# Adding two expert results to a resident sum: vector instructions replaced by accumulating transfers

## The chip, the core and the metric

The kernel runs on one core of one Trainium2 chip. Such a core has a matrix engine (TensorE, PE in the rows), a vector engine (DVE), a scalar engine (ACT), a general engine (POOL), an engine that only issues transfers (SP), and 16 DMA engines that move bytes between the chip's memory (HBM) and the core's own memory (SBUF, 128 partitions). Transfers can be issued from SP's, ACT's and POOL's queues. The metric is the device time of one execution in microseconds, as the median of several.

## The reference

4,096 tokens of 128 numbers go through a random-feature layer with a residual and a layer norm, then attention in 16 independent batches of 256 tokens, then a mixture of 8 experts of which each token uses its best two, and a last layer norm:

```python
x = _layernorm(x + _L0_attn_ref(x, ...))
h = x + attention(layer_norm(x, ln1_w, ln1_b), ...)        # 16 batches x 256 tokens, 16 heads
ffn = h + moe_ff(layer_norm(h, ln2_w, ln2_b), ...)         # 8 experts, top 2
return _layernorm(x + ffn)
# moe_ff, per token t:  out = sum over its two experts e of  we * (gelu(t @ w1[e] + b1[e]) @ w2[e] + b2[e])
```

So the last step for each token is: base (`x + h`) plus first expert's result plus second expert's result, and a layer norm over 128 numbers. The attention has no mask and no positions, so the order of the tokens within a batch is free.

## The kernel before, in words

Every engine has its own hand-written program, and semaphores order them. There are three stages.

The first stage (up to about 427 us) is a software pipeline over the 16 batches (`run_bodies`). For each batch it leaves `x + h` in `base_all`, an SBUF tensor of 128 partitions by 32 tiles by 128 numbers (`base`, L553 to L556, on POOL), and scatters one row per token and chosen expert into `sorted_dram`, so that the rows of one expert lie together. Each row carries in its last column the row of `result_dram` to which its result will go; `result_row` (L517, L580) counts these rows.

The second stage (427 to 615 us) runs over 71 tiles of 128 sorted rows (`run_tiles`). SP loads the tile and the expert's weights (L473, L466), PE, ACT and DVE compute the expert, and POOL scatters the 128 gated results to `result_dram` (`put`, L613 to L621). The first results of all tokens are the first 4,096 rows of `result_dram`, the second results the next 4,096. Four result buffers take turns.

The third stage (from 615 us) works on 8 chunks of 4 tiles (CT = 4, CHUNKS = 8). SP waits until all results are stored (L480) and then loads 16 transfers of 256 KB, for each chunk the first and the second results, into two SBUF tensors (L486). For each chunk POOL adds the first results to `base_all` (L629), DVE adds the second (L1413, `last_sum`), DVE takes mean and variance (L1418, L1422, `last_moments`), ACT forms 1/std by a logarithm and an exponential (L1053, L1055), DVE forms the shift (L1427, `last_shifts`), ACT writes the normalised rows (L1047, `last_norm`), and SP stores the chunk (L490). ACT's program takes the logarithm and exponential of chunk c before the normalisation of chunk c-1; DVE's program runs in the order sum(c), shift(c-1), moments(c).

```python
            for c in range(CHUNKS):
                tiles = slice(c * CT, (c + 1) * CT)
                for which, dst in enumerate((first_all, second_all)):
                    sp.dma_start(dst[:, tiles, :], r_v[which][:, tiles, :]).then_inc(results_back[c], 16)
```

Token (tile t, partition p) is row 128 t + p of the input, the output and of each half of `result_dram`. A partition's 4 rows of a chunk therefore lie apart in HBM, and each contiguous run is one row of 128 numbers, 512 bytes.

Of the kernel before, what the change touches and what calls it, by code (L numbers as in the profile page):

```python
# [29 lines left out]
ACT = mybir.ActivationFunctionType  # L30
# [138 lines left out]
def build(nc, x, x_t, w_in_t, xis, proj, ln1_w, ln1_b, ln2_w, ln2_b, w_qkv, b_qkv, w_o, b_o, w_gate,  # L169
          w1_b1, w2, b2, out):  # L170
    ctx = ExitStack()
    with ctx:
# [111 lines left out]
        first_all = probs[:].rearrange("p a t (s d) -> p (a t s) d", d=D)  # L284
        second_all = x1_all
# [86 lines left out]
        results_back = [sem(f"results_back{c}") for c in range(CHUNKS)]  # L372
        add1, add2, last_stats, last_aggr = sem("add1"), sem("add2"), sem("last_stats"), sem("last_aggr")
# [5 lines left out]
        x_v = x.rearrange("(t p) d -> p t d", p=P)  # L379
        out_v = out.rearrange("(t p) d -> p t d", p=P)  # L380
# [3 lines left out]


        @block.sync
        def _(sp):
# [9 lines left out]
            def load_x(tiles, loaded):  # L397
                sp.dma_start(xt_all[:, tiles.start * P:tiles.stop * P], x_t[:, tiles.start * P:tiles.stop * P]).then_inc(loaded, 16)
                sp.dma_start(x1_all[:, tiles, :], x_v[:, tiles, :]).then_inc(loaded, 16)
# [79 lines left out]
            for p in range(PUT):  # L479
                sp.wait_ge(result_stored[p], 16 * ((MOE_TILES + PUT - 1 - p) // PUT))  # L480

            r_v = result_dram[0:TOPK * TOKENS, :].rearrange("(s t p) d -> s p t d", s=TOPK, p=P)
            for c in range(CHUNKS):
                tiles = slice(c * CT, (c + 1) * CT)
                for which, dst in enumerate((first_all, second_all)):
                    sp.dma_start(dst[:, tiles, :], r_v[which][:, tiles, :]).then_inc(results_back[c], 16)  # L486
            for c in range(CHUNKS):
                tiles = slice(c * CT, (c + 1) * CT)
                sp.wait_ge(last_done, c + 1)
                sp.dma_start(out_v[:, tiles, :], first_all[:, tiles, :]).then_inc(out_stored, 16)  # L490
# [4 lines left out]
        def _(pool):  # L495
# [21 lines left out]
            pool.iota(result_row[:], pattern=[[P, TB], [TOKENS, TOPK]], base=0, channel_multiplier=1, **iota).then_inc(pool_consts, 1)  # L517
# [54 lines left out]
            def copy_rows(body):  # L572
# [7 lines left out]
                pool.tensor_scalar(result_row[:], result_row[:], float(SEQ), None, ALU.add).then_inc(counted_row, 1)  # L580
# [310 lines left out]
        def _(a):  # L891
# [151 lines left out]
            def last_norm(c):  # L1043

                a.wait_ge(last_shift, c + 1)
                for t in range(CT):
                    last = a.activation(first_all[:, c * CT + t, :], base_all[:, c * CT + t, :], ACT.Identity,  # L1047
                                        bias=chunk_shift[:, c % 2, t:t + 1], scale=chunk_rstd[:, c % 2, t:t + 1])
                last.then_inc(last_done, 1)
# [12 lines left out]
        def _(v):  # L1062
# [367 lines left out]
            last_sum(0)  # L1430
            last_moments(0)
            for c in range(1, CHUNKS):
                last_sum(c)
                last_shifts(c - 1)
                last_moments(c)
# [30 lines left out]
```

## Time and profile before

| | |
|---|---|
| median of 3 runs (lowest to highest) | 644.33 us (643.87 to 646.21) |
| the profiled execution: its own time | 648.31 us |
| the profiled execution: its span in the trace | 646.5 us |
| busy in the span: PE / DVE / ACT / POOL | 505.0 / 422.7 / 368.1 / 262.5 us |
| last result of the second stage landed | about 614.7 us |
| third stage, from there to the end | about 31.8 us |

The span is the stretch that the trace covers; the execution's own time is 1.8 us more. Durations below are of that one execution, which lies 4.0 us above the median of the runs, so a difference worked out in the span is carried over to the median.

### The profile page before, as it was taken

To read this page: it belongs to the slowest core of one execution; us is meant where nothing else is said; L and a number is where in the kernel's file an instruction comes from. 1 tells how busy PE (TensorE), PEld (TensorE's weight loads), DVE (VectorE), ACT (ScalarE), POOL (GpSimd) and SP (SyncE) were. 2 spreads that over 40 slices of the span, in tenths; PEclk is the share of its full clock that TensorE was granted. 3 is DMA by queue.
4 is the path that set the end of the run, shared out by engine and by line. 5 is a ranking of instruction groups with operands and counts; after the bars stand their busy time and mean duration, and the time that the engine had idled before them with its cause. 6 is when DMAs were issued, how large, how long until landed. Compare 5 with 4: busy or idle time off the path is not lost.

```text
span 646.5 us, 15551 instructions
## 1 busy us (share of the span) xinstructions
PE 505.0 (78%) x3821; PEld 389.1 (60%) x3822; DVE 422.7 (65%) x1454; ACT 368.1 (57%) x985; POOL 262.5 (41%) x386
## 2 busy tenths in 40 slices
PE   4266988899898989989898988338889999899700
PEld 2244766666576666656666655137787787788600
DVE  7445679888988988898898766623333334344366
ACT  3454776667677666767776747124444444444427
POOL 9200025235425523552553344413445454454641
PEclk9969899999999999999999979759989999999955
DMA  3287323312331331233133120045556556556394
GB/s 102 80 245 201 103 50 115 108 58 67 115 88 40 99 110 56 62 114 97 44 87 110 54 66 17 30 116 153 152 158 156 153 161 155 155 156 170 100 256 134
DMA packets 70946, 72.63 MB, mean 112 GB/s; under 512 B 8480, under 2 KB 57248, under 8 KB 70784
## 3 DMA queue, kind: packets, MB, share of 16 engines
q1 hardware_dynamic: 64608, 59.95, 34.5%
q0 software_dynamic: 4544, 9.39, 4.3%
q10 hardware_dynamic: 1760, 2.89, 1.5%
q8 instruction: 15, 0.25, 0.2%
q14 instruction: 19, 0.16, 0.1%
HBM read 47.61 MB, written 24.59 MB: 112 GB/s over the span
## 4 chain that ended last, share of the span: by engine, by line
PE 33%; SPq 17%; DVE 16%; issue 13%; ACT 9%; DMA 7%; POOL 2%; ACTq 1%; DVEq 0%; POOLq 0%
PE bank L701 7%; PE bank L734 7%; PE bank L720 5%; SPq L469 4%; SPq L463 4%; DVE row_max L1157 4%; ACT probs L970 4%; SPq L473 4%; SPq L466 4%; PE bank L672 3%; DVE max_parts L1173 2%; DMA key_pack<-spill 2%; PE bank L709 2%; DMA key_pack<-sorted_dram 2%; DVE stats L1087 2%
## 5 line engine op out<-in xcount | busy, mean ns | idle before, releaser
L1157 DVE TENSOR_REDUCE row_max<-bank 128x2 f32<-128x512 f32 x256 | 170.1, 682 | 44.8 <-PE bank L701 43.6
L970 ACT ACTIVATE probs<-bank 128x512 f32<-128x512 f32 x256 | 147.5, 601 | 18.1 <-PE bank L720 13.9
L1035 ACT ACTIVATE v_ext<-bank,w_ring 128x128 f32<-128x128 f32 x284 | 81.2, 368 | 104.8 <-PE bank L862 104.8
L701 PE MATMUL bank<-key_pack,query_pack 96*128 96x512 f32 x256 | 112.8, 453 | 28.3 <-DMA key_pack<-spill 14.6
L720 PE MATMUL bank<-query_pack,key_pack 128*128 128x256 f32 x512 | 115.6, 313 | 8.0 <-ACT query_pack L956 4.4
L619 POOL DMA_INDIRECT result_dram<-probs,goes_to x71 | 69.4, 977 | 101.2 <-DVE probs L1396 89.9
L588 POOL DMA_INDIRECT sorted_dram<-rows,place_i x64 | 64.3, 1005 | 109.1 <-DVE rows L1250 94.5
L720 PEld LDWEIGHTS bank<-query_pack,key_pack 128*128 128x128 f32 x512 | 89.2, 193 | 25.4 <-ACT probs L970 12.2
L701 PEld LDWEIGHTS bank<-key_pack,query_pack 96*128 96x128 f32 x256 | 48.6, 195 | 61.6 <-DVE row_max L1157 36.7
L870 PE MATMUL bank<-w_sb,v_ext 128*128 x568 | 81.9, 288 | 0.4 <-ACT v_ext L1035 0.4
L1387 DVE TENSOR_SCALAR got_t<-bank,ln_cols 128x128 f32<-128x128 f32 x71 | 29.1, 410 | 79.2 <-PE bank L855 79.2
L862 PE MATMUL bank<-got_t,w_ring 128*128 128x128 f32 x568 | 77.6, 281 | 0.0
L570 POOL TENSOR_TENSOR qk_lo<-qk,qk_hi 128x512 fp32r<-128x512 f32 x16 | 20.4, 1272 | 132.5 <-ACT qk_hi L928 132.5
L870 PEld LDWEIGHTS bank<-w_sb,v_ext 128*128 128x128 f32 x568 | 69.6, 193 | 6.5 <-issue 1.8
L862 PEld LDWEIGHTS bank<-got_t,w_ring 128*128 128x128 f32 x568 | 71.7, 198 | 0.0
L734 PE MATMUL bank<-probs,v_ext 128*32 128x256 f32 x1024 | 69.4, 389 | 1.1 <-ACT probs L970 0.3
L963 ACT ACTIVATE mixed_v<-bank 128x256 f32<-128x256 f32 x64 | 24.5, 383 | 43.3 <-PE bank L734 43.2
L855 PE MATMUL bank<-ident,key_pack 128*128 128x128 f32 x71 | 23.3, 328 | 31.9 <-DMA key_pack<-sorted_dram 30.9
L1393 DVE TENSOR_TENSOR down<-bank,b_sb 128x128 f32<-128x128 f32 x71 | 20.7, 292 | 33.9 <-issue 25.7
L956 ACT ACTIVATE query_pack<-bank 32x256 fp32r<-32x256 f32 x64 | 24.1, 377 | 32.1 <-PE bank L709 24.8
L734 PEld LDWEIGHTS bank<-probs,v_ext 128*32 128x32 f32 x1024 | 26.9, 110 | 23.6 <-ACT probs L970 5.6
L855 PEld LDWEIGHTS bank<-ident,key_pack 128*128 128x128 f32 x71 | 10.1, 142 | 43.2 <-issue 36.3
(157 smaller groups left out, 765.7 us busy)
## 6 DMA issues: line engine op xcount, KB each, us to landing
w_ring<-w_b_dram SPq DMA_DIRECT2D x71, 258.0 KB, 2.7
spill<-qk_hi SPq DMA_DIRECT2D x32, 256.0 KB, 2.3
query_pack<-spill SPq DMA_DIRECT2D x16, 384.0 KB
key_pack<-spill SPq DMA_DIRECT2D x64, 96.0 KB
key_pack<-sorted_dram SPq DMA_DIRECT2D x71, 65.0 KB, 2.1
spill<-qk_lo SPq DMA_DIRECT2D x32, 128.0 KB, 2.0
probs<-result_dram SPq DMA_DIRECT2D x8, 256.0 KB, 5.2
x_all<-result_dram SPq DMA_DIRECT2D x8, 256.0 KB, 5.5
```

Of the source, the lines that this page charges most:

```text
L588: pool.indirect_dma_start(out=sorted_dram, out_offset=bass.IndirectOffsetOnAxis(ap=place_i[:, n:n + 1], axis=0), in_=rows[body.p][:, t, s, ...
L619: pool.indirect_dma_start(out=result_dram, out_offset=bass.IndirectOffsetOnAxis(ap=goes_to[p][:, 0:1], axis=0), in_=gated[p], in_offset=No ...
L701: pe.matmul(score_bank[u % 2][:, :], query_pack[body.p][0:96, g, qt * P:(qt + 1) * P], key_pack[body.p][0:96, h:h + 2, :], start=True, sto ...
L720: last = pe.matmul(exp_bank[j % 2][:, kt * SEQ:(kt + 1) * SEQ], key_pack[p][:, GH * gg + j, kt * P:(kt + 1) * P], query_pack[p][:, gg, :], ...
L734: last = pe.matmul(pv_bank[VW * j:VW * j + VW, 0:SEQ], v_ext[p][:, kt, GH * gg + j, :], probs[:, GH * (gg % 2) + j, kt, :], start=kt == 0, ...
L855: pe.transpose(got_bank[:, 0:P], got[q % GOT][:, 0:D], ident[:]).then_inc(got_turned, 1)
L862: last = pe.matmul(up_bank[q % 2][:, c * P:(c + 1) * P], w1_ring[q % UPW][:, c * P:(c + 1) * P], got_t[q % 2][:], start=True, stop=True)
L870: last = pe.matmul(down_bank[p][:, 0:D], act_t[p][:, c * P:(c + 1) * P], w2_cols[:, c * D:][:, bass.ds(col, D)], start=c == 0, stop=c == H ...
L970: a.activation(probs[:, GH * ((g + 1) % 2) + j, :, :], exp_bank[j % 2][:, :], ACT.Exp, scale=SCALE).then_inc(exp_done, 1)
L1035: last = a.activation(act_t[q % 2][:, c * P:(c + 1) * P], up_bank[q % 2][:, c * P:(c + 1) * P], ACT.Gelu_apprx_tanh, bias=w1_ring[q % UPW] ...
L1157: v.reduce_max(row_max[g % 2][:, qt, 2 * pair:2 * pair + 2], score_bank[u % 2][:, :].rearrange("p (h k) -> p h k", h=2), AX.X).then_inc(sc ...
L1387: v.tensor_scalar(got_t[p][:], got_bank[:, 0:P], ln_cols[:, 2:3], ln_cols[:, 3:4], ALU.mult, ALU.add).then_inc(got_t_done, 1)
```

## The change

The results are no longer loaded into SBUF tensors of their own. POOL itself waits for the stored results and issues 16 transfers from `result_dram` straight into `base_all` with an addition (`accum_op`): first the 8 chunks of first results without a wait between them, then for each chunk, once its first addition has landed, the second results. `last_sum` and POOL's additions are gone; DVE's moments of a chunk wait for its second transfer. SP only stores the output. The normalised rows still go to the space of `probs`.

The assignment of tokens to partitions is changed with it: a partition now holds 2 consecutive tokens of each batch for input and output (runs of 1 KB in HBM), and in `result_dram` partition p's 32 rows are consecutive (16 KB), so a partition's 4 rows of a chunk are one run of 2 KB. `x_t` is rearranged on the host to match, and `result_row` counts accordingly.

```diff
-        first_all = probs[:].rearrange("p a t (s d) -> p (a t s) d", d=D)
-        second_all = x1_all
+        out_all = probs[:].rearrange("p a t (s d) -> p (a t s) d", d=D)
...
-        x_v = x.rearrange("(t p) d -> p t d", p=P)
-        out_v = out.rearrange("(t p) d -> p t d", p=P)
+        x_v = x.rearrange("(b p t) d -> p b t d", p=P, t=TB)
+        out_v = out.rearrange("(b p t) d -> p b t d", p=P, t=TB)
...
+        r_v = result_dram[0:TOPK * TOKENS, :].rearrange("(s p t) d -> s p t d", s=TOPK, p=P)
...
-            for p in range(PUT):
-                sp.wait_ge(result_stored[p], 16 * ((MOE_TILES + PUT - 1 - p) // PUT))
-
-            r_v = result_dram[0:TOPK * TOKENS, :].rearrange("(s t p) d -> s p t d", s=TOPK, p=P)
-            for c in range(CHUNKS):
-                tiles = slice(c * CT, (c + 1) * CT)
-                for which, dst in enumerate((first_all, second_all)):
-                    sp.dma_start(dst[:, tiles, :], r_v[which][:, tiles, :]).then_inc(results_back[c], 16)
...
-            pool.iota(result_row[:], pattern=[[P, TB], [TOKENS, TOPK]], base=0, channel_multiplier=1, **iota).then_inc(pool_consts, 1)
+            pool.iota(result_row[:], pattern=[[1, TB], [TOKENS, TOPK]], base=0, channel_multiplier=TILES, **iota).then_inc(pool_consts, 1)
...
+            pool.wait_ge(base_done, BATCHES)
+            for p in range(PUT):
+                pool.wait_ge(result_stored[p], 16 * ((MOE_TILES + PUT - 1 - p) // PUT))
+
+            def add_results(c, which, added):
+                tiles = slice(c * CT, (c + 1) * CT)
+                pool.dma_start(base_all[:, tiles, :], r_v[which][:, tiles, :], accum_op=ALU.add).then_inc(added[c], 16)
+
             for c in range(CHUNKS):
-                tiles = slice(c * CT, (c + 1) * CT)
-                pool.wait_ge(results_back[c], 32)
-                pool.tensor_tensor(base_all[:, tiles, :], first_all[:, tiles, :], base_all[:, tiles, :], ALU.add).then_inc(add1, 1)
+                add_results(c, 0, first_added)
+            for c in range(CHUNKS):
+                pool.wait_ge(first_added[c], 16)
+                add_results(c, 1, second_added)
...
-            def last_sum(c):
-                tiles = slice(c * CT, (c + 1) * CT)
-                v.wait_ge(results_back[c], 32)
-                v.wait_ge(add1, c + 1)
-                v.tensor_tensor(base_all[:, tiles, :], base_all[:, tiles, :], second_all[:, tiles, :], ALU.add).then_inc(add2, 1)
-
             def last_moments(c):
-                v.wait_ge(add2, c + 1)
+                v.wait_ge(second_added[c], 16)
```

At the end of POOL's program, behind the last scatters (`goes_to` holds the rows to which a tile's results go), POOL stood before with one addition per chunk, each behind a wait for that chunk's loads:

```order
L619 DMA result_dram<-probs,goes_to1 10112x128 [waits gated_done,goes_done]
L617 CAST goes_to2<-key_pack0 128x1 [waits result_stored2,got_loaded6]
L619 DMA result_dram<-probs,goes_to2 10112x128 [waits gated_done,goes_done]
L629 TENSOR_TENSOR base_all<-probs,base_all 128x512 [waits results_back0]
L629 TENSOR_TENSOR base_all<-probs,base_all 128x512 [waits results_back1]
L629 TENSOR_TENSOR base_all<-probs,base_all 128x512 [waits results_back2]
```

In the changed program the same place reads:

```order
L615 DMA result_dram<-probs,goes_to2 10112x128 [waits gated_done,goes_done]
L628 DMA base_all<-result_dram 128x512 [waits result_stored2,result_stored1,result_stored3,result_stored0,base_done]
L628 DMA base_all<-result_dram 128x512 x7
L628 DMA base_all<-result_dram 128x512 [waits first_added0]
L628 DMA base_all<-result_dram 128x512 [waits first_added1]
L628 DMA base_all<-result_dram 128x512 [waits first_added2]
```

POOL's wait for the stored results, which was SP's, now stands ahead of eight transfers in a row, and the second results of chunk 0 come ninth.

On DVE, at the start of the third stage, a chunk began with the sum, and the next chunk's sum stood ahead of the shift:

```order
L1413 TENSOR_TENSOR base_all<-base_all,x_all 128x512 [waits add1,results_back0]
L1418 BN_STATS chunk_stats<-base_all 128x6 [waits add2]
L1418 BN_STATS chunk_stats<-base_all 128x6 x3
L1422 BN_AGGR chunk_mean_var<-chunk_stats 128x2 [waits last_stats]
L1422 BN_AGGR chunk_mean_var<-chunk_stats 128x2 x3
L1413 TENSOR_TENSOR base_all<-base_all,x_all 128x512 [waits add1,results_back1]
L1427 SCALAR_TENSOR_TENSOR chunk_shift<-chunk_mean_var,chunk_rstd 128x4 [waits last_rstd]
```

In the changed program:

```order
L1417 BN_STATS chunk_stats<-base_all 128x6 [waits second_added0]
L1417 BN_STATS chunk_stats<-base_all 128x6 x3
L1421 BN_AGGR chunk_mean_var<-chunk_stats 128x2 [waits last_stats]
L1421 BN_AGGR chunk_mean_var<-chunk_stats 128x2 x3
L1426 SCALAR_TENSOR_TENSOR chunk_shift<-chunk_mean_var,chunk_rstd 128x4 [waits last_rstd]
L1417 BN_STATS chunk_stats<-base_all 128x6 [waits second_added1]
```

The two sums are gone from DVE's row of work, and the moments themselves wait for a transfer.

## Rows read from the trace of the kernel before

**Rows 1.** The page: its span and the busy time of each engine.

```profile
span 646.5 us, 15551 instructions
PE 505.0 (78%) x3821; PEld 389.1 (60%) x3822; DVE 422.7 (65%) x1454; ACT 368.1 (57%) x985; POOL 262.5 (41%) x386
```

**Rows 2.** The chain that ended last, from 611 us: start us, us, what.

```profile
612.41 2.25 DMA result_dram<-probs,goes_to
...
614.80 0.39 SPq L486
...
616.33 4.72 DMA x_all<-result_dram
621.05 0.07 issue
621.12 1.27 POOL base_all L629
...
622.49 0.69 DVE base_all L1413
623.18 1.14 DVE chunk_shift L1427
```

**Rows 3.** Timeline of chunk 0 and on: start us, us, engine, line, out<-in [idle before].

```profile
618.75 1.26 POOL L629 TENSOR_TENSOR base_all<-probs,base_all 128x512 f32<-128x512 f32 x1 [5.36 <-DMA x_all<-result_dram]
...
620.84 0.87 DVE L1418 BATCH_NORM_STATS2 chunk_stats<-base_all 128x6 f32<-128x128 f32 x4
...
622.16 0.30 ACT L1053 ACTIVATE chunk_log<-chunk_mean_var,eps_col 128x4 f32<-128x4 f32 x1 [11.54 <-DVE chunk_mean_var L1422]
...
634.34 0.30 ACT L1053 ACTIVATE chunk_log<-chunk_mean_var,eps_col 128x4 f32<-128x4 f32 x1 [1.41 <-DVE chunk_mean_var L1422]
```

**Rows 4.** Timeline of the last chunks.

```profile
636.18 0.66 DVE L1413 TENSOR_TENSOR base_all<-base_all,x_all 128x512 f32<-128x512 f32 x1
636.32 0.28 ACT L1053 ACTIVATE chunk_log<-chunk_mean_var,eps_col 128x4 f32<-128x4 f32 x1
...
636.63 0.20 ACT L1055 ACTIVATE chunk_rstd<-chunk_log 128x4 f32<-128x4 f32 x1
636.74 1.63 ACT L1047 ACTIVATE probs<-base_all,chunk_shift,chunk_rstd 128x128 f32<-128x128 f32 x4
...
638.28 0.28 ACT L1053 ACTIVATE chunk_log<-chunk_mean_var,eps_col 128x4 f32<-128x4 f32 x1
...
638.90 0.87 DVE L1418 BATCH_NORM_STATS2 chunk_stats<-base_all 128x6 f32<-128x128 f32 x4
...
640.24 0.28 ACT L1053 ACTIVATE chunk_log<-chunk_mean_var,eps_col 128x4 f32<-128x4 f32 x1
...
640.66 3.17 ACT L1047 ACTIVATE probs<-base_all,chunk_shift,chunk_rstd 128x128 f32<-128x128 f32 x8
```

**Rows 5.** L1427 and L1413 on DVE: ns min/median/max, first and last start.

```profile
L1427 DVE SCALAR_TENSOR_TENSOR chunk_shift<-chunk_mean_var,chunk_rstd x8: 149/164/1220, 623.1 to 640.8; 128x4 f32<-128x4 f32 x8
L1413 DVE TENSOR_TENSOR base_all<-base_all,x_all x8: 656/675/1224, 620.1 to 638.1; 128x512 f32<-128x512 f32 x8
```

**Rows 6.** Transfers at 622 to 630 us: DMA rate in 40 slices, packets.

```profile
GB/s 289 289 292 289 287 297 284 292 289 294 289 292 287 294 287 289 294 287 292 284 300 287 294 284 292 289 287 292 289 292 289 292 289 289 294 284 297 282 294 287
DMA packets 4675, 2.32 MB, mean 290 GB/s; under 512 B 143, under 2 KB 4675, under 8 KB 4675
```

**Rows 7.** Transfers at 427 to 437 us: rate in 40 slices, issues with us to landing.

```profile
GB/s 0 0 54 156 56 0 58 91 83 215 388 207 62 119 83 77 91 116 264 396 132 92 171 4 83 116 165 405 289 4 158 104 0 99 33 99 338 355 132 106
...
w_ring<-w_b_dram SPq DMA_DIRECT2D x5, 258.0 KB, 2.7
key_pack<-sorted_dram SPq DMA_DIRECT2D x4, 65.0 KB, 2.2
```

**Rows 8.** The result loads L486 and POOL's transfers L540, L619: ns min/median/max.

```profile
L486 SPq DMA_DIRECT2D probs<-result_dram x8: 388/738/1156, 614.8 to 625.5; - x8
...
DMA to landing us min/median/max: 3.0/5.3/5.7
L540 POOL DMA_DIRECT2D sorted_dram<-pad_rows x7: 540/540/872, 14.3 to 17.9; - x7
...
DMA to landing us min/median/max: 1.9/2.2/2.4
L619 POOL DMA_INDIRECT result_dram<-probs,goes_to x71: 975/977/987, 440.6 to 612.4; - x71
```

**Rows 9.** The stores of the output and the first loads of x: ns, us to landing.

```profile
L490 SPq DMA_DIRECT2D out_dram<-probs x8: 372/372/407, 627.6 to 643.9; - x8
...
L399 SPq DMA_DIRECT2D x_all<-x_dram x3: 433/434/881, 2.6 to 33.1; - x3
...
  POOL xsq L529: 0.6, 1
```

More of the change, by code:

```diff
@@ L370, in build @@
         result_stored = [sem(f"result_stored{p}") for p in range(PUT)]
-        results_back = [sem(f"results_back{c}") for c in range(CHUNKS)]
-        add1, add2, last_stats, last_aggr = sem("add1"), sem("add2"), sem("last_stats"), sem("last_aggr")
+        first_added = [sem(f"first_added{c}") for c in range(CHUNKS)]
+        second_added = [sem(f"second_added{c}") for c in range(CHUNKS)]
+        last_stats, last_aggr = sem("last_stats"), sem("last_aggr")
         last_log, last_rstd, last_done = sem("last_log"), sem("last_rstd"), sem("last_done")
@@ L398, in load_x @@
                 sp.dma_start(xt_all[:, tiles.start * P:tiles.stop * P], x_t[:, tiles.start * P:tiles.stop * P]).then_inc(loaded, 16)
-                sp.dma_start(x1_all[:, tiles, :], x_v[:, tiles, :]).then_inc(loaded, 16)
+                sp.dma_start(x1_all[:, tiles, :].rearrange("p (b t) d -> p b t d", t=TB),
+                             x_v[:, tiles.start // TB:tiles.stop // TB, :, :]).then_inc(loaded, 16)
             load_x(slice(0, FIRST_TILES), loaded_x0)
@@ L489, in _ @@
                 sp.wait_ge(last_done, c + 1)
-                sp.dma_start(out_v[:, tiles, :], first_all[:, tiles, :]).then_inc(out_stored, 16)
+                sp.dma_start(out_v[:, c * CT // TB:(c + 1) * CT // TB, :, :],
+                             out_all[:, tiles, :].rearrange("p (b t) d -> p b t d", t=TB)).then_inc(out_stored, 16)
             sp.wait_ge(out_stored, 16 * CHUNKS)
@@ L579, in copy_rows @@
                 apart(pool, pool_consts, (copied_row, 2 * b + 2))
-                pool.tensor_scalar(result_row[:], result_row[:], float(SEQ), None, ALU.add).then_inc(counted_row, 1)
+                pool.tensor_scalar(result_row[:], result_row[:], float(TB), None, ALU.add).then_inc(counted_row, 1)
             def scatter(body):
@@ L1046, in last_norm @@
                 for t in range(CT):
-                    last = a.activation(first_all[:, c * CT + t, :], base_all[:, c * CT + t, :], ACT.Identity,
+                    last = a.activation(out_all[:, c * CT + t, :], base_all[:, c * CT + t, :], ACT.Identity,
                                         bias=chunk_shift[:, c % 2, t:t + 1], scale=chunk_rstd[:, c % 2, t:t + 1])
@@ L1446 @@
     x = np.asarray(L0_attn_x).reshape(TOKENS, D)
+    x_t = x.reshape(BATCHES, P, TB, D).transpose(3, 0, 2, 1).reshape(D, TOKENS)
     b1_columns = np.asarray(L0_ffn_b1).reshape(EXPERTS, HC, P).transpose(0, 2, 1)
@@ L1449 @@
     given = {
-        "x": x, "x_t": x.T, "w_in_t": np.asarray(L0_attn_input_weights).T, "xis": L0_attn_xis,
+        "x": x, "x_t": x_t, "w_in_t": np.asarray(L0_attn_input_weights).T, "xis": L0_attn_xis,
         "proj": L0_attn_proj_matrix, "ln1_w": L0_ffn_ln1_w, "ln1_b": L0_ffn_ln1_b, "ln2_w": L0_ffn_ln2_w,
```

2 lines of the change are left out of this document (removed).

## The prediction

> **What bounds the kernel now.** I start with the page. Its engine shares [rows 1] describe the whole span and say little here, because the change acts almost only on the last 32 us, where PE does nothing. The chain that ended last [rows 2] shows how that stage begins: the last scatter lands 2.25 us after 612.41, SP issues the first load at 614.80, and from then on the chain runs through the loads, POOL's addition, DVE's addition and DVE's moments. The timeline [rows 3] gives the rhythm. POOL's first addition starts at 618.75, chunk 0's moments at 620.84, its logarithm on ACT at 622.16. From there to the logarithm of chunk 4 at 634.34 are four periods of (634.34 - 622.16)/4 = 3.05 us. The last chunks [rows 4] go faster: the logarithms start at 636.32, 638.28 and 640.24, a period of 1.96 us, in which ACT does 0.28 + 0.20 + 1.63 = 2.1 us of overlapping work without a gap. So 1.96 us per chunk is what ACT (with the loop through DVE) can do when data are there, and 3.05 us is what it does while transfers and POOL's additions are under way. Two things happen then. The transfers run flat at 290 GB/s [rows 6], which is 262,144 B / 290 GB/s = 0.90 us for each of the 16. And DVE's shift, 0.16 us in the median, takes up to 1.22 us, DVE's sum up to 1.22 instead of 0.68 [rows 5], in the stretch in which POOL is adding; in the last three chunks, where POOL is through, neither does.
>
> From the last logarithm at 640.24 to the end of the span at 646.5 are 6.3 us (two normalisations, the store and its landing); from the start of a chunk's moments to its logarithm 622.16 - 620.84 = 1.3 us.
>
> **What is removed.** Eight additions on POOL (1.27 us each) and eight on DVE (0.68 us). In the steady period they cost nothing: at 636.18 DVE's sum of 0.66 us runs beside ACT's logarithm and exponential, for which DVE would wait anyway [rows 4]. What their removal can give back is the slow rhythm of the first chunks: four periods of 3.05 instead of 1.96, 4 x 1.09 = 4.4 us. This needs data to be there in time.
>
> **What is added.** Sixteen transfers from POOL's queue, each of 256 KB, with an addition. The order matters more than the engine. Before, the two loads of chunk 0 were the first two of sixteen. Now its second addition is the ninth, and DVE waits for it. Nothing of DVE's or ACT's last stage can start earlier, since every chunk's second addition stands behind all eight first ones.
>
> With d for the time that one accumulating transfer occupies the DMA engines:
>
> - Transfers start at 614.80 as before. POOL stands behind its own last scatter as SP did, and nothing else is queued behind it.
> - Fixed time from issue to landing: the shortest landing of a result load was 3.0 us [rows 8]; minus 0.9 us of moving, 2.1 us. POOL's plain transfers, 65 KB, landed in 1.9 to 2.4 us [rows 8], the same size. Taken: 2.1.
> - The second addition of chunk 0 lands at 614.8 + 2.1 + 9 d = 616.9 + 9 d.
> - Then 0.1 us to the moments, 1.3 to the first logarithm, 7 periods of 1.96 = 13.7, and 6.3 to the end: **end = 638.3 + 9 d**, as long as d is under 1.96.
> - Above that the transfers set the period, and the end is 616.9 + 16 d + 0.1 + 1.3 + 6.3 = **624.6 + 16 d**.
>
> It breaks even with the span of 646.5 at d = 0.91 us. That is the 0.90 us which a plain 256 KB load takes now: an accumulating transfer that is as fast as today's load changes nothing, because what the faster rhythm gives back (4.4 us) is spent on the later start.
>
> **What d is.** No row shows an accumulating transfer, so it is bounded from both sides by what lies nearest.
>
> - Below: a plain copy of equally long runs. A partition's run is now 2 KB. The expert weights have rows of 2,064 B, and the slices of a quarter of a microsecond in which they move show 388, 396 and 405 GB/s [rows 7]; at 390 GB/s d = 0.67, end 644.3 (-2.2 us). POOL's issuing sets a floor of the same kind: 0.54 us for a plain transfer, 0.98 for a scatter [rows 8]. At 0.98 the end would be 647.1 (+0.6).
> - Middle: the addition in SBUF needs the old value of `base_all` as well as the result, so twice the bytes have to be read for the same bytes written. At twice 0.67, d = 1.34, end 650.4 (+3.9). By landing times, a weight load of 258 KB takes 2.7 us against 2.1 to 2.2 for a tile of 65 KB [rows 7]; 193 KB more in 0.5 to 0.6 us is 0.80 us for 256 KB, doubled 1.6, end 652.7 (+6.2). At today's 290 GB/s, doubled, d = 1.81, end 654.6 (+8.1).
> - Above: nothing overlaps from one transfer to the next, each takes the 3.0 us of a lone load: end 624.6 + 48 = 672.6 (+26).
>
> I take d = 1.5, between 1.34 and 1.6, since the 2 KB rows are the nearest in shape and the double read is the least that the operation needs. End 638.3 + 13.5 = 651.8, **+5.3 us**: chunk 0's logarithm comes at 631.8 instead of 622.16, 9.7 us later, and 4.4 us come back.
>
> The Trainium skill (Collectives: The Full Stack, "The bandwidth ceiling: the fold count and why AG ≠ RS ≠ AR") says of the addition in a DMA engine that the add itself costs nothing and the two source reads do, which halve the rate. No run here shows it yet. Its figure of about 31 GB/s per engine would be 16 x 31 / 2 = 248 GB/s, an estimate from that page: d = 1.06 and an end of 647.8, +1.3 us.
>
> **What is moved or rearranged, at nothing.** Loads of x in runs of 1 KB: one wait of 0.6 us on POOL hangs on them [rows 9], and that wait is all that can go; at most 0.6 us. Stores of the output in runs of 1 KB: the last begins at 643.9 [rows 9] and at best is a few tenths shorter. Scatters whose rows are now 16 KB apart: one leaves every (612.4 - 440.6)/70 = 2.45 us, with four buffers, so a landing would have to grow from 2.25 to over 9 us to be felt; only the last one's landing is on the chain, about 1 us if it grew by half. SP's 16 issues vanish; they ran ahead of the data.
>
> **The rivals.**
>
> *The additions are free and d is that of a copy* (0.67 to 1.2 us), not slower: 644.3 to 649.1 in the span, -2.2 to +2.6 us. For it: longer runs move at 390 instead of 290 GB/s. Against it: the extra read. It decides at d below 1.26, where the loss is under 0.5%. Even here the gain ends at about 2 us, because at 1.96 us per chunk ACT then sets the pace.
>
> *The additions go through the engines poorly*, each row's read, read and write in turn, d of 2 us and more: at 2.5, 664.6 (+18); at 3.0, +26. For it: where a transfer here reads what another wrote, a whole landing of 2.25 us lies between [rows 2], and no row shows such steps in a pipeline. Against it: eight transfers are queued at once, so 16 engines have work from several.
>
> *A real gain* needs d under 0.56, 470 GB/s of results beside as many bytes read from SBUF; no slice of these rows moves that.
>
> **How the numbers follow.** The profiled execution took 648.31 us, 1.8 more than its span; the median of the runs is 644.33. Carried over, +5.3 gives 649.6. About 0.5%, 3.2 us, is what a measurement here can tell from no change. Forecast (d 1.2 to 1.96): 0.42, own range 646.9 to 653.7; copy rate: 0.27; poor: 0.28; gain: 0.03. Of the forecast's share, 0.03 stays within 0.5% (d under 1.26). So faster 0.03, same 0.30, slower 0.67. The range runs from 643.0 (copy rate, nearly all of it) to 668 (d of about 2.8).
>
> **What would show it.** Right: on DVE the moments of chunk 0 start near 630 us; logarithms then come every 1.96 us; the shift takes 0.16 us throughout; transfers into `base_all` land 1.5 us apart; POOL issues eight in a row and then at the pace of landings. Wrong: moments of chunk 0 before 627 (copy rate), or periods over 2 us with ACT waiting on transfers (poor rate). A second stage that grows would mean that the scatters' new spacing costs something I put at nothing.

## The result, and the profile after

The changed kernel takes 651.91 us (median of 4 runs, 649.79 to 653.22), the kernel before 644.97 us beside it (4 runs). The ratio is 1.0096, 95% interval 1.0059 to 1.0133: about 6 us or 1% slower. The profiled execution took 653.16 us and has a span of 651.4.

The chain that ended last, from the last scatter on (start us, us, what), answers [rows 2]:

```profile
610.54 2.25 DMA result_dram<-probs,goes_to
...
613.47 4.58 POOL base_all L628 x5
618.05 12.10 DMA base_all<-result_dram
...
630.17 0.88 DVE chunk_stats L1417 x4
```

The last result lands at 610.54 + 2.25 = 612.79. From there the chain holds nothing but POOL's issues and one wait of 12.1 us for transfers into `base_all`, and DVE starts at 630.17, 17.4 us after the landing. Before, it started its moments 6.2 us after it (612.41 + 2.25 = 614.66, and 620.84 [rows 3]).

The timeline of the same stretch answers [rows 3] and [rows 4]:

```profile
613.47 9.04 POOL L628 DMA_DIRECT2D base_all<-result_dram  x10 [1.96 <-DMA result_dram<-probs,goes_to]
622.77 0.86 POOL L628 DMA_DIRECT2D base_all<-result_dram  x1 [0.25 <-DMA base_all<-result_dram]
...
629.16 0.86 POOL L628 DMA_DIRECT2D base_all<-result_dram  x1 [0.39 <-DMA base_all<-result_dram]
630.17 0.87 DVE L1417 BATCH_NORM_STATS2 chunk_stats<-base_all 128x6 f32<-128x128 f32 x4 [20.67 <-DMA base_all<-result_dram]
...
631.49 0.30 ACT L1058 ACTIVATE chunk_log<-chunk_mean_var,eps_col 128x4 f32<-128x4 f32 x1 [22.74 <-DVE chunk_mean_var L1421]
...
645.24 0.28 ACT L1058 ACTIVATE chunk_log<-chunk_mean_var,eps_col 128x4 f32<-128x4 f32 x1
...
645.66 3.17 ACT L1052 ACTIVATE probs<-base_all,chunk_shift,chunk_rstd 128x128 f32<-128x128 f32 x8
```

Read three things here. POOL issues ten transfers in a row, and then one whenever a first addition has landed: 622.77, 624.03 and so on to 629.16, (629.16 - 622.77)/5 = 1.28 us apart. Chunk 0's moments wait 20.67 us for a transfer. From the first logarithm (631.49) to the last (645.24) are 13.75 us, seven periods of 1.96 without a gap: DVE and ACT now run at their own pace, and all they do is start late.

The shift on DVE, which answers [rows 5] (ns min/median/max, first and last start):

```profile
L1426 DVE SCALAR_TENSOR_TENSOR chunk_shift<-chunk_mean_var,chunk_rstd x8: 161/162/164, 632.1 to 645.8; 128x4 f32<-128x4 f32 x8
```

and the transfers' rate from 615 to 640 us in 40 slices:

```profile
GB/s 49 138 184 164 161 138 151 164 161 151 125 167 197 206 210 203 206 203 200 206 206 197 203 210 206 207 206 200 203 203 206 197 210 206 208 215 213 275 303 85
```

The shift never takes more than 164 ns now. The rate is 125 to 184 GB/s in most of the first seven microseconds, then a flat 200 to 210, until the stores of the output join in at the end.

The page's row of POOL's queue, before (queue, kind: packets, MB, share of 16 engines):

```profile
q0 software_dynamic: 4544, 9.39, 4.3%
```

and after:

```profile
q0 software_dynamic: 6848, 13.58, 8.0%
```

Sixteen transfers added 2,304 packets, 144 each: one for each partition's 2 KB and 16 more. Their share grew by 3.7% of 651.4 us, which is 24 us of all 16 engines or 1.5 us per transfer.

Since the third stage is what the change is about, single profiles are compared by the time from the landing of the last scatter to the end of the span. In the profiles of this study that landing itself came anywhere between 609.6 and 618.3 us, in programs whose first two stages are the same but for the layout. Before, the stage took 646.5 - 614.66 = 31.8 us; after, 651.4 - 612.79 = 38.6 us, 6.8 us more, and the medians differ by 6.9.

### The profile page after: what moved, and what is told of

It reads as the page before. It is cut to its first block, busy times and chain, and to the rows that moved or that the text cites. A ratio compares the mean times of both kernels' runs of the same rounds, so it can differ in the third digit from the quotient of the medians.

```text
span 651.4 us, 15526 instructions
## 1 busy us (share of the span) xinstructions
PE 503.1 (77%) x3821; PEld 386.7 (59%) x3822; DVE 413.6 (63%) x1446; ACT 367.1 (56%) x985; POOL 266.0 (41%) x394
## 3 DMA queue, kind: packets, MB, share of 16 engines
q1 hardware_dynamic: 54368, 55.76, 30.4%
HBM read 47.61 MB, written 24.59 MB: 111 GB/s over the span
## 4 chain that ended last, share of the span: by engine, by line
PE 32%; SPq 18%; DVE 14%; issue 13%; ACT 10%; DMA 8%; POOL 3%; ACTq 1%; DVEq 0%; POOLq 0%
PE bank L739 7%; PE bank L706 7%; PE bank L725 5%; SPq L472 5%; SPq L466 4%; ACT probs L975 4%; DVE row_max L1162 4%; SPq L469 4%; SPq L476 4%; PE bank L677 3%; DVE max_parts L1178 2%; DMA key_pack<-spill 2%; PE bank L714 2%; DMA base_all<-result_dram 2%; ACT probs L1052 2%
## 5 line engine op out<-in xcount | busy, mean ns | idle before, releaser
L975 ACT ACTIVATE probs<-bank 128x512 f32<-128x512 f32 x256 | 147.3, 600 | 17.4 <-PE bank L725 13.2
L860 PE MATMUL bank<-ident,key_pack 128*128 128x128 f32 x71 | 23.1, 325 | 32.0 <-DMA key_pack<-sorted_dram 30.5
L961 ACT ACTIVATE query_pack<-bank 32x256 fp32r<-32x256 f32 x64 | 24.1, 376 | 31.0 <-PE bank L714 24.3
```

Source lines behind the costliest of these rows:

```text
L860: pe.transpose(got_bank[:, 0:P], got[q % GOT][:, 0:D], ident[:]).then_inc(got_turned, 1)
L975: a.activation(probs[:, GH * ((g + 1) % 2) + j, :, :], exp_bank[j % 2][:, :], ACT.Exp, scale=SCALE).then_inc(exp_done, 1)
```

## The experiments

All times in this table are microseconds after the last scatter landed (its start on POOL's timeline plus 2.25), in the profile of each kernel; the last column is the measured ratio to the kernel before. The rows without a ratio, apart from before, rest on a single execution.

| kernel | moments of chunk 0 | first logarithm | last logarithm | stage | ratio [95% interval] |
|---|---|---|---|---|---|
| before | 6.2 | 7.5 | 25.6 | 31.8 | |
| the change | 17.4 | 18.7 | 32.5 | 38.6 | 1.0096 [1.0059, 1.0133] |
| layout alone | 6.0 | 7.4 | 25.4 | 31.6 | 1.0007 [0.9980, 1.0034] |
| plain copies, same queue | 11.7 | 13.0 | 26.7 | 32.9 | |
| first additions alone | 5.2 | 6.5 | 21.2 | 27.3 | |
| interleaved | 12.3 | 13.6 | 29.8 | 36.1 | 1.0056 [1.0030, 1.0082] |
| 512-byte runs | 18.5 | 19.9 | 33.6 | 39.9 | |
| wide first transfers | 15.3 | 16.6 | 30.4 | 36.5 | |
| spaced issues | 19.8 | 21.1 | 34.9 | 41.0 | |
| half and half | 9.3 | 10.6 | 25.1 | 31.3 | 0.9981 [0.9953, 1.0009] |
| one queue | 8.3 | 9.6 | 24.3 | 30.5 | 0.9984 [0.9957, 1.0011] |
| paced loads | 6.4 | 7.7 | 27.1 | 33.2 | 1.0018 [0.9998, 1.0039] |
| wide and paced | 9.0 | 10.3 | 27.4 | 33.6 | 1.0037 [1.0014, 1.0060] |
| two plain chunks | 6.2 | 7.5 | 22.6 | 28.8 | 0.9958 [0.9933, 0.9982] |

**The layout alone.** The change's layout with before's third stage; SP loads, POOL and DVE add.

```diff
+            for c in range(CHUNKS):
+                tiles = slice(c * CT, (c + 1) * CT)
+                for which, dst in enumerate((out_all, second_all)):
+                    sp.dma_start(dst[:, tiles, :], r_v[which][:, tiles, :]).then_inc(results_back[c], 16)
...
-                add_results(c, 0, first_added)
+                pool.tensor_tensor(base_all[:, tiles, :], out_all[:, tiles, :], base_all[:, tiles, :], ALU.add).then_inc(add1, 1)
```

> The change's assignment of tokens to partitions (2 KB runs in the results), with the third stage of before: SP loads, POOL and DVE add. Theory A: the loads run at about 390 instead of 290 GB/s, chunk 0 is ready about 0.5 us earlier, the slow rhythm under POOL's additions ends 1 to 3 us earlier; 1 to 3 us less than before, and a second stage as long as before. Theory D (the new spacing of scattered rows and loads costs something that was put at nothing): slower than before by 1 us or more, in the second stage.

Ratio 1.0007, 0.9980 to 1.0034; the stage is 0.3 us shorter than before, so the layout costs nothing that can be told, as was put down for it. The gain of 1 to 3 us did not come, although the loads are faster: their rate in 40 slices from 614 to 624 us,

```profile
GB/s 0 0 0 16 74 139 336 287 377 328 295 287 303 320 295 336 361 361 369 311 328 336 303 344 361 320 352 385 377 377 410 369 402 393 393 369 410 377 410 402
```

and DVE's sums:

```profile
L1416 DVE TENSOR_TENSOR base_all<-base_all,x_all x8: 657/658/1767, 619.2 to 637.1; 128x512 f32<-128x512 f32 x8
```

Where before had a flat 290 GB/s [rows 6], this has 287 to 377 and then up to 410. But with data there earlier POOL adds without pause (seven additions in 10.07 us). One of DVE's sums takes 1.77 us, and DVE's shift takes 1.1 to 1.2 us until POOL's last addition ends at 630.1, and 0.16 after it:

```profile
620.03 10.07 POOL L632 TENSOR_TENSOR base_all<-probs,base_all 128x512 f32<-128x512 f32 x7 [0.97 <-DMA x_all<-result_dram]
...
629.01 1.11 DVE L1430 SCALAR_TENSOR_TENSOR chunk_shift<-chunk_mean_var,chunk_rstd 128x4 f32<-128x4 f32 x1
...
631.92 0.16 DVE L1430 SCALAR_TENSOR_TENSOR chunk_shift<-chunk_mean_var,chunk_rstd 128x4 f32<-128x4 f32 x1
```

The slow rhythm of before's first chunks goes with POOL and DVE working at once, and faster loads do not cure it.

**The addition alone.** The same transfers on the same queue, copying; both additions are left out.

```diff
-                pool.dma_start(base_all[:, tiles, :], r_v[which][:, tiles, :], accum_op=ALU.add).then_inc(added[c], 16)
+                pool.dma_start(base_all[:, tiles, :], r_v[which][:, tiles, :]).then_inc(added[c], 16)
```

> The 16 transfers keep their queue, order, sizes and waits, but copy instead of adding (the results overwrite the base and each other, so the additions are left out). Theory A (the read of the old value costs the second half of the time): a transfer takes 0.7 to 1.0 us, the latter by POOL's issuing; chunk 0's moments start about 11.5 us after the last store has landed instead of 17.4, and the stage takes about 33 us. Theory C (POOL's issuing of the transfers, or its queue, sets the pace, not the addition): moments of chunk 0 start at 17 us as in the change, transfers 1.3 us apart, stage 38 to 39 us.

The stage is 32.9 us, as theory A had it, and moments start at 11.7 instead of 17.4. Its chain, its rate from 609 to 629 us, and its row of POOL's queue:

```profile
613.77 4.31 POOL base_all L628 x8
618.08 6.64 DMA base_all<-result_dram
```

```profile
GB/s 8 123 0 57 74 0 98 33 0 0 0 0 131 303 344 328 320 287 205 254 279 311 303 328 361 385 393 369 320 328 393 393 377 369 303 352 361 213 66 16
```

```profile
q0 software_dynamic: 5824, 13.58, 6.2%
```

The rate is mostly 300 to 393 GB/s, with a dip to 205, where the adding ones stay at 200 to 210. In packet time it is (6.2 - 4.3)% of 646.0 us, 12.3 us or 0.77 us per transfer, against 1.5: over the whole train the addition doubles the time of the engines, at the same queue, order and size. In the steady part the factor is less, some 350 GB/s against 204, or 1.7.

The packets also differ, 80 per transfer instead of 144, as if a copy put two partitions' runs in one packet and an addition did not. The size of the packets is not what halves the rate: copies in runs of 512 bytes moved at 290 GB/s before [rows 6], and additions in runs of 8 KB at about 205 (wide first transfers, below).

The start can be divided, too. Of the change's 11.2 us of later start, 5.5 are there with copies in the same order (11.7 against 6.2); the addition brings the other 5.7.

**The order alone: first additions only.** The second results are left out of the sum.

```diff
             for c in range(CHUNKS):
                 add_results(c, 0, first_added)
-            for c in range(CHUNKS):
-                pool.wait_ge(first_added[c], 16)
-                add_results(c, 1, second_added)
...
-                v.wait_ge(second_added[c], 16)
+                v.wait_ge(first_added[c], 16)
```

> Only the 8 accumulating transfers of the first results; the second results are left out of the sum, and DVE's moments of a chunk wait for its first addition. Theory A (what hurts is that a chunk's last addition is ninth to sixteenth in line): chunk 0's moments start about 5 us after the last store has landed, all chunks follow at ACT's 1.96 us, stage about 26 to 27 us, 12 less than the change, 5 less than before. Theory C (POOL's issues set the pace, about 1 us each): the same start, the same 1.96. If the stage is longer than 29 us, an accumulating transfer costs more than 1.96 us when it is alone, and the order is not the cause.

27.3 us, moments at 5.2, near enough to theory A:

```profile
612.03 7.26 POOL L628 DMA_DIRECT2D base_all<-result_dram  x8 [1.96 <-DMA result_dram<-probs,goes_to]
...
616.53 0.88 DVE L1414 BATCH_NORM_STATS2 chunk_stats<-base_all 128x6 f32<-128x128 f32 x4 [8.46 <-DMA base_all<-result_dram]
```

Eight adding transfers from the same queue let DVE begin a microsecond before the kernel before does, and all but one logarithm (2.9 us after the first) come every 1.96 us. So one slow transfer ahead of the moments does not delay them; the change's 11.2 us of late start come of standing ninth behind slow ones, order and slowness together.

**Interleaved order.**

```diff
-            for c in range(CHUNKS):
-                add_results(c, 0, first_added)
-            for c in range(CHUNKS):
-                pool.wait_ge(first_added[c], 16)
-                add_results(c, 1, second_added)
+            SKEW = 3
+            for c in range(CHUNKS + SKEW):
+                if c < CHUNKS:
+                    add_results(c, 0, first_added)
+                if c >= SKEW:
+                    pool.wait_ge(first_added[c - SKEW], 16)
+                    add_results(c - SKEW, 1, second_added)
```

> Only the order of POOL's 16 accumulating transfers changes: first results of chunks 0 to 3, then second results of chunk 0, first of 4, second of 1, and so on. Theory A (late start: the ninth transfer lets DVE begin, and each transfer occupies the engines 1.3 to 1.6 us because twice the bytes are read): the second results of chunk 0 are now the fifth transfer and land about 11 us after the last store has landed instead of 17; the last transfer lands as before, about 26 us after it, and 7.7 us follow. Third stage about 33.7 us instead of 38.6: 5 us less than the change, 2 us more than before. Theory B (the order is of no matter, the sum of sixteen slow transfers sets the end): no less than 1 us better than the change.

Moments start 5.1 us earlier than in the change, but the stage is only 2.5 us shorter: 36.1, where 33.7 were expected, and still longer than before. Five chunks now come 2.6 us apart, two adding transfers each, so the transfers set the pace there, and the last three still need ACT's 1.96 each, which my sum had left out. Both halves of theory A are seen, the earlier start and the slow transfers; theory B is not.

**512-byte runs.** The change on the layout of before.

```diff
-        r_v = result_dram[0:TOPK * TOKENS, :].rearrange("(s p t) d -> s p t d", s=TOPK, p=P)
+        r_v = result_dram[0:TOPK * TOKENS, :].rearrange("(s t p) d -> s p t d", s=TOPK, p=P)
```

(and the loads of x, the stores and `result_row` with it)

> The change's accumulating transfers and their order, on the assignment of tokens to partitions of before: every run in HBM is 512 bytes, four per partition and transfer instead of one of 2 KB. Theory A (what counts is the read rate at the length of the run, twice): 290 GB/s halved, 1.8 us per transfer instead of 1.28 in the steady part, moments of chunk 0 at 20 to 22 us after the last store has landed instead of 17.4, stage 41 to 44 us. Theory C (POOL's writing of the transfers is a limit of its own, and here there are four times as many pieces to write): POOL's issue of one transfer grows from 0.86 to 2 us or more, landings follow the issues at over 2 us, stage over 45 us.

39.9 us, 1.3 more than the change and less than either theory gave. The rate from 610 to 640 us, in 40 slices:

```profile
GB/s 49 71 16 82 6 0 0 0 46 106 178 118 178 143 167 160 178 178 184 171 180 175 180 172 180 176 177 177 173 178 172 178 171 175 176 176 176 179 180 181
```

It settles near 176 GB/s, d = 1.49 us, where half of 290 would be 145. An adding transfer does not move at simply half of the copy's rate at the same run length: 176 of 290 for short runs, 204 of some 350 for 2 KB. POOL's issues did get longer, as theory C has it (1.41 us at least, instead of 0.86), but the sixteen start 1.1 us apart on average (614.2 to 630.8), less than d, and do not set the pace.

**Wide first transfers.**

```diff
-            for c in range(CHUNKS):
-                add_results(c, 0, first_added)
+            WIDE = 4
+            for w in range(CHUNKS // WIDE):
+                tiles = slice(w * WIDE * CT, (w + 1) * WIDE * CT)
+                pool.dma_start(base_all[:, tiles, :], r_v[0][:, tiles, :], accum_op=ALU.add).then_inc(first_added[w], 16)
             for c in range(CHUNKS):
-                pool.wait_ge(first_added[c], 16)
+                pool.wait_ge(first_added[c // WIDE], 16)
                 add_results(c, 1, second_added)
```

> The first results come in 2 accumulating transfers of 1 MB instead of 8 of 256 KB (8 KB runs); the second ones as in the change. The first transfers of the change move at some 157 GB/s while POOL issues ten in a row, the later ones at 204. Theory C2 (POOL's issuing slows the transfers under way): with two issues the first half runs at 204 GB/s or more, the second results of chunk 0 land about 14 us after the last store has landed instead of 17.3, stage about 35.5 us. Theory E (the first microseconds are slow by themselves, whoever issues): as the change, 38 to 39 us, rate again near 160 in the first 6 us.

36.5 us, and the rate from 610 to 640 us is 200 GB/s and more soon after the start:

```profile
GB/s 87 0 0 0 175 44 164 229 229 208 197 208 219 229 208 197 218 240 112 178 199 208 205 197 210 202 205 202 202 208 205 205 270 384 138 284 66 71 279 0
```

The stage is a microsecond longer than theory C2 had it. Still, this spoke for C2, that POOL's burst of issues slows the transfers. The next kernel takes the burst away and keeps the size.

**Spaced issues.**

```diff
             for c in range(CHUNKS):
+                if c > 2:
+                    pool.wait_ge(first_added[c - 3], 16)
                 add_results(c, 0, first_added)
```

> The change with one more wait: the first addition of chunk c is issued only when that of chunk c-3 has landed; sizes and order stay. Theory C2 (issuing in a burst slows the transfers under way): the rate in the first microseconds is near 200 GB/s, second results of chunk 0 land 14 to 15.5 us after the last store has landed instead of 17.3, stage 36 to 37 us. Theory F (256 KB pieces are slow at the start whatever the issuing, and only the 1 MB pieces were fast): rate near 160 GB/s as before, stage 38.5 us or more.

41.0 us, longer than the change. Its rate in the 20 us from the last landing:

```profile
GB/s 0 0 0 0 33 49 143 201 148 160 160 180 197 193 127 107 217 135 94 102 156 143 123 164 201 168 168 184 107 111 135 168 135 135 111 147 160 168 188 197
```

With at most three transfers under way, for the first 12.5 us, it is 94 to 217, mostly 100 to 170; and it needs six more microseconds to come to 190 after POOL has begun to issue nine in a row. So a burst of issues does not explain the slow first transfers: without one they are slower still. The kernel with 512-byte runs says the same: POOL issues there without a break until 635.4 us, and the rate is 171 to 180 GB/s in the ten microseconds before that and 176 to 181 after it. Theory F's numbers came, a rate of 160 or less for the most part and more than 38.5 us. Its reason is not shown by that. Nor is the number of transfers under way enough: few of them fits here, but in the interleaved kernel some four to six at a time came to 200 GB/s, and the last two of the change still moved 0.30 MB in the 1.6 us from 635.4 us, 188 GB/s.

**Half and half.** POOL's transfers add the first results, SP loads the second ones plainly, DVE adds them.

```diff
+            for c in range(CHUNKS):
+                tiles = slice(c * CT, (c + 1) * CT)
+                sp.dma_start(second_all[:, tiles, :], r_v[1][:, tiles, :]).then_inc(results_back[c], 16)
...
-            for c in range(CHUNKS):
-                pool.wait_ge(first_added[c], 16)
-                add_results(c, 1, second_added)
...
+                v.tensor_tensor(base_all[:, tiles, :], base_all[:, tiles, :], second_all[:, tiles, :], ALU.add).then_inc(add2, 1)
```

> First results are added by POOL's 8 accumulating transfers, second results are loaded plainly by SP (2 KB runs) and added by DVE; nothing is added on POOL. Theory A: chunk 0 needs one accumulating and one or two plain transfers, its sum starts about 5 us after the last store has landed, and DVE's sum hides beside ACT's logarithm and exponential; a chunk's transfers take 1.3 + 0.7 = 2.0 us, which is ACT's own 1.96, so the stage takes about 27 us: 5 us less than before, 12 less than the change. If an accumulating transfer stays at 1.6 us, 2.3 us per chunk: about 29.5 us. Theory C (POOL's issuing is what is slow): 27 to 29 us as well, with gaps between landings that follow POOL's issues.

31.3 us instead of 27: the rhythm of 2 us is there, the start is not. Its timeline at the start:

```profile
612.76 5.52 SPq L487 DMA_DIRECT2D x_all<-result_dram  x8
613.30 7.26 POOL L635 DMA_DIRECT2D base_all<-result_dram  x8 [1.95 <-DMA result_dram<-probs,goes_to]
621.22 0.69 DVE L1422 TENSOR_TENSOR base_all<-base_all,x_all 128x512 f32<-128x512 f32 x1 [11.88 <-DMA base_all<-result_dram]
```

SP begins to issue half a microsecond before POOL, both issue side by side until about 617 us, and the first addition, on which chunk 0's sum waits, lands 7.9 us after its issue.

**Paced loads, and wide and paced.** The half-and-half kernel with SP's loads spread (the edit is against it); then the first results in four transfers of two chunks as well.

```diff
             for c in range(CHUNKS):
                 tiles = slice(c * CT, (c + 1) * CT)
+                if c:
+                    sp.wait_ge(first_added[max(c - 2, 0)], 16)
                 sp.dma_start(second_all[:, tiles, :], r_v[1][:, tiles, :]).then_inc(results_back[c], 16)
```

> The half-and-half kernel again (first results by 8 accumulating transfers from POOL, second results loaded plainly by SP and added by DVE), but SP issues the load of chunk c only when the first addition of chunk c-2 has landed (of chunk 0 for chunk 1). Theory A (SP's eight loads at once delayed the first addition): the sum of chunk 0 starts about 6 us after the last store has landed instead of 8.6, about 2 us per chunk after that, stage 28 to 29.5 us against 31.3 there and 31.8 before: 2 to 3.5 us faster than before. If the first addition still lands after 7 us or more, SP's loads were not what delayed it.

> As the kernel with paced loads, but the first results come in 4 accumulating transfers of 512 KB (two chunks each), and SP's loads of chunks 0 and 1 start at once, those of the next two when the first pair has landed, and so on. Theory C2 (a burst of POOL issues slows the transfers under way): the additions run at 200 GB/s or more from the first, but a chunk waits for its pair: chunk 0's sum at 7 to 8 us, then 2 us per chunk, stage 29 to 30 us. Without that theory: the first pair at 160 GB/s beside two plain loads lands after 8 to 9 us, stage 30 to 31 us.

Both miss: 33.2 and 33.6 us, and by its ratio the second is slower than before. The first one's timeline shows half of the theory right and the other half wrong:

```profile
620.93 0.69 DVE L1424 TENSOR_TENSOR base_all<-base_all,x_all 128x512 f32<-128x512 f32 x1 [8.96 <-DMA base_all<-result_dram]
...
628.16 0.69 DVE L1424 TENSOR_TENSOR base_all<-base_all,x_all 128x512 f32<-128x512 f32 x1 [5.22 <-DMA x_all<-result_dram]
```

The first addition does land earlier (the sum at 5.7 us after the last landing instead of 8.6). But the plain load of chunk 1, free to go from then on, keeps DVE waiting until 628.16, over 7 us. Beside a backlog of adding transfers a load of another queue is slow too; the landing times of SP's eight loads say the same:

```profile
DMA to landing us min/median/max: 2.8/7.9/9.3
```

In the second kernel chunks 0 and 1 come 1.96 us apart, and then chunk 2's sum waits 3.35 us for its plain load in the same way.

**One queue.** Half and half, with both kinds issued by POOL, chunk by chunk.

```diff
             for c in range(CHUNKS):
+                tiles = slice(c * CT, (c + 1) * CT)
                 add_results(c, 0, first_added)
+                pool.dma_start(second_all[:, tiles, :], r_v[1][:, tiles, :]).then_inc(results_back[c], 16)
...
```

> As the half-and-half kernel (first results by accumulating transfers, second results loaded plainly and added by DVE), but both kinds are issued by POOL in the order first of chunk 0, second of chunk 0, first of chunk 1, and so on, instead of the plain ones all at once from SP. Theory A (in the half-and-half kernel SP's eight loads went through the engines ahead of the first accumulating transfers, which landed only 7.9 us after their issue): chunk 0's sum starts 5.5 to 6.5 us after the last store has landed instead of 8.6, 2.0 to 2.3 us per chunk, stage 28 to 29.5 us, against 31.3 there and 31.8 before; 2 to 3.5 us faster than before. Theory C: POOL issues 1.5 us per chunk, no limit, the same. If accumulating and plain transfers of one queue get in each other's way, a chunk takes 2.7 us and the stage 33 us.

30.5 us, 1.3 less than before in the profile but more than the 28 to 29.5 expected; by the ratio no difference can be told. Chunk 0's sum starts at 7.5 us instead of 5.5 to 6.5: it waits for the first plain load, which stands second in the queue. Later chunks come every 1.96 to 1.99 us up to the sixth, the last two 2.3 and 2.5 us apart.

**Two plain chunks.** What waits first is loaded plainly; the adding transfers come behind, where two chunks of work cover them.

```diff
+PLAIN = 2
...
+                if c < PLAIN:
+                    pool.dma_start(out_all[:, tiles, :], r_v[0][:, tiles, :]).then_inc(first_added[c], 16)
+                else:
+                    add_results(c, 0, first_added)
                 pool.dma_start(second_all[:, tiles, :], r_v[1][:, tiles, :]).then_inc(results_back[c], 16)
...
+                if c < PLAIN:
+                    v.tensor_tensor(base_all[:, tiles, :], base_all[:, tiles, :], out_all[:, tiles, :], ALU.add).then_inc(add0, 1)
```

> The kernel with one queue (30.5 us of third stage there), but chunks 0 and 1 get their first results by plain loads too, and DVE adds both for them; chunks 2 to 7 keep the accumulating transfer for the first results. Theory A (a slow transfer hurts where DVE waits for it first, and costs nothing behind): chunk 0's moments start 5.5 to 6.5 us after the last store has landed instead of 8.3, chunk 1's logarithm comes 2.8 us after chunk 0's because of the second sum, then 1.96 us per chunk; stage 28 to 29 us, about 3 us less than before, ratio 0.995. Rival (the accumulating transfers of the later chunks run out before ACT does): logarithms over 2.3 us apart from chunk 3 on, stage 30 us or more.

28.8 us and a ratio of 0.9958, 0.9933 to 0.9982: 0.4% faster than the kernel before, and by the two ratios 1.4% faster than the change. Its timeline:

```profile
622.99 0.69 DVE L1423 TENSOR_TENSOR base_all<-base_all,probs 128x512 f32<-128x512 f32 x1 [8.17 <-DMA x_all<-result_dram]
623.72 0.69 DVE L1425 TENSOR_TENSOR base_all<-base_all,x_all 128x512 f32<-128x512 f32 x1
...
625.76 0.30 ACT L1062 ACTIVATE chunk_log<-chunk_mean_var,eps_col 128x4 f32<-128x4 f32 x1 [11.69 <-DVE chunk_mean_var L1434]
...
628.38 0.30 ACT L1062 ACTIVATE chunk_log<-chunk_mean_var,eps_col 128x4 f32<-128x4 f32 x1 [2.09 <-DVE chunk_mean_var L1434]
...
638.85 0.69 DVE L1425 TENSOR_TENSOR base_all<-base_all,x_all 128x512 f32<-128x512 f32 x1 [0.53 <-DMA x_all<-result_dram]
...
640.90 0.30 ACT L1062 ACTIVATE chunk_log<-chunk_mean_var,eps_col 128x4 f32<-128x4 f32 x1 [0.47 <-DVE chunk_mean_var L1434]
```

Both sums of chunk 0 run back to back, the second logarithm comes 2.6 us after the first, and transfers are felt again only at the end (the last sum waits 0.53 us). Plain loads for all chunks, with both sums on DVE, were not tried. Chunk 1's 2.62 us with two sums, taken for all seven periods, would be 18.3 us from first to last logarithm instead of the 15.1 here, an estimate from these rows that gives the gain back.

## Why the prediction was right

- **The forecast.** +5.3 us; the stage grew by 6.8, the medians by 6.9. The likeliest case (slower by the double read and the late start) is the one that occurred. That the moments began at 630.17, as close to the predicted 630 as can be, is luck: the last scatter landed 1.9 us earlier in this profile than in the one of before (612.79 and 614.66). Counted from that landing they were expected after 15.8 us and began after 17.4.
- **The sum's frame held.** Fixed parts as worked out: 7 periods of 1.96 (13.75 measured), 6.2 us after the last logarithm instead of 6.3. The slow rhythm gave back 4.3 us instead of 4.4: from first to last logarithm 18.1 us before and 13.75 after. The late start cost 11.2 us instead of 9.7. That first additions alone start early and run at ACT's pace shows that the place in line costs the start; copies in the same places show that the place alone would have cost about half of it.
- **What was off is the size of the start.** POOL's first issue came 0.7 us after the landing, not 0.1: 0.53 us lie between its last wait and the issue. And d, put at 1.5, averages (17.4 - 0.7 - 2.1 - 0.1)/9 = 1.61 over the nine transfers that count, 1.28 in the steady part. The two make up the 1.5 us that the start was short of. The 2.1 us are kept from the plain loads; the earliest landing of an adding transfer in the change is 4.3 us, so some of the excess may be fixed time and not d. The middle bound of 1.34, twice the copy of 2 KB rows, came near the steady 1.28, in part by luck: this kernel's own copies move at some 350 GB/s, 0.75 us each, and the steady factor is 1.7, not 2. What the bound lacked is the slower first part.
- **The double read.** Copying in place of adding halves the packet time (0.77 against 1.5 us), so the addition is what costs it. That the extra time is the read of the old value is an inference; no row counts reads from SBUF, and the HBM bytes read are 47.61 MB before and after. The rule of the Trainium skill (Collectives: The Full Stack, "The bandwidth ceiling: the fold count and why AG ≠ RS ≠ AR"), that such an add costs its second read and not the add, fits these numbers in its factor of about two. The estimate of 248 GB/s worked out from its figure is not reached: 204 here, in the steady part.
- **The rivals.** Additions at a copy's rate did not occur; the kernel that copies shows what they would have given, 32.9 us, 1.1 more than before and within the -2.2 to +2.6 us of that case. The poor rate did not occur here; in the kernel with spaced issues it came near at the start (at 140 GB/s d is 1.9). A gain did not occur.
- **What was put at nothing** was nothing that can be told: the layout alone gives 1.0007 (0.9980 to 1.0034), and the last scatter lands after 2.25 us as before.

What stays open is why the first 7 to 9 us are slower (18 us in the kernel with spaced issues). Neither a burst of issues nor the number of transfers under way explains it. The plain loads of 2 KB runs show a little of it too (287 to 377 GB/s, then up to 410, in the kernel with the layout alone); the 1 MB transfers do not.

## What to carry to other kernels

An addition within a transfer takes work off the vector engines at about twice the transfer time, so ask which engine waits for the first piece, and whether the vector work was on the path at all; here it was hidden beside ACT for all but the chunks where POOL and DVE hindered each other. Issue the pieces in the order in which they are consumed: eight transfers ahead of the one that is waited for cost 11 us, more than everything that was saved. Here the order alone was not enough: interleaved, the adding transfers still set a pace of 2.6 us per chunk, and the kernel stayed 0.6% slower than before. Use the slow kind where work in hand covers it, and the plain kind for what is waited for first.

## What the runs showed of the hardware that was not expected

- An adding transfer of 2 KB runs moves in 144 packets and a copying one in 80, and the adding rate depends little on the run: 176 GB/s at 512 bytes, 204 at 2 KB, about 205 with the 8 KB runs of the 1 MB transfers.
- The first adding transfers are slow: mostly 125 to 184 GB/s for seven microseconds in the change, then 200 to 210. With at most three under way at the start the rate was mostly 100 to 170, yet the last two of the change moved at 188.
- A plain load of 256 KB, which lands in 3.0 us at best [rows 8], had a median of 7.9 beside a backlog of adding transfers on another queue (before, with all sixteen loads issued at once, 5.3 [rows 8]).
- The landing of the last scatter varied by 8.7 us between profiles (609.6 to 618.3), more than the 6.8 us by which the change lengthens the third stage.
